# A fused block matmul and GELU on eight cores: two units stored early through ACT's queue, two loads moved to SP's queue

**Profiler page.** How to read it: one execution, slowest core, us unless ns; L and a number is a source line. 1 busy time by engine, 2 the same in 40 slices (tenths; PEclk the granted TensorE clock), 3 DMA queues, 4 the chain that set the end, 5 groups by cost and what they waited for, 6 DMA issues and landing times.

```text
span 203.5 us, 1190 instructions; the slowest of 8 cores (200.5 to 203.5 us)
## 1 busy us (share of the span) xinstructions
PE 131.8 (65%) x256; PEld 40.7 (20%) x256; DVE 88.6 (44%) x128; ACT 68.5 (34%) x65; POOL 0.2 (0%) x4
## 2 busy tenths in 40 slices
PE   0569999999999999999999999808980000000000
PEld 0223323232322222222222222203220000000000
DVE  0124666666666666666676767602660000000000
ACT  0040246464645454545454545470542000000000
POOL 0000000000000000000000000000000000000000
PEclk9999999999999999999999999975997555555555
DMA  4999999999999999999999999999999999999995
GB/s 122 286 312 307 345 345 319 336 320 343 339 326 348 328 340 343 319 338 372 406 341 353 349 295 220 328 336 355 415 353 350 350 343 349 348 360 348 355 355 220
DMA packets 6486, 67.24 MB, mean 330 GB/s; under 512 B 720, under 2 KB 848, under 8 KB 1104
## 3 DMA queue, kind: packets, MB, share of 16 engines
q1 hardware_dynamic: 6048, 63.97, 92.8%
q10 hardware_dynamic: 432, 3.21, 5.0%
HBM read 33.62 MB, written 33.55 MB: 330 GB/s over the span
## 4 chain that ended last, share of the span: by engine, by line
PE 57%; DMA 14%; issue 3%; DVE 1%; ACT 1%; SPq 0%; DVEq 0%; ACTq 0%
PE products L133 53%; DMA places<-x 14%; PE parked L133 4%; DVE places L144 1%; ACT places L158 1%; SPq L115 0%; DVEq L142 0%; ACTq L156 0%
## 5 line engine op out<-in xcount | busy, mean ns | idle before, releaser
L133 PE MATMUL products<-places,weights 128*128 128x512 f32 x240 | 119.5, 620 | 11.3 <-DMA places<-x 6.6
L144 DVE TENSOR_TENSOR places<-products,places 128x512 f32<-128x512 f32 x120 | 83.0, 692 | 47.6 <-PE products L133 47.6
L158 ACT ACTIVATE places<-places 128x1024 f32<-128x1024 f32 x60 | 63.4, 1057 | 73.7 <-DVE places L144 73.7
L133 PEld LDWEIGHTS products<-places,weights 128*128 128x128 f32 x240 | 36.5, 190 | 94.2 <-issue 94.2
L133 PE MATMUL parked<-places,weights 128*128 128x512 f32 x12 | 8.6, 879 | 1.8 <-DMA places<-x 1.7
L133 PE MATMUL products<-head,weights 128*128 128x512 f32 x4 | 3.8, 1094 | 7.3 <-DMA weights<-wc 7.3
L144 DVE TENSOR_TENSOR parked<-parked,places 128x512 f32<-128x512 f32 x6 | 4.2, 700 | 6.2 <-PE parked L133 6.2
L144 DVE TENSOR_TENSOR head<-products,head 128x512 f32<-128x512 f32 x2 | 1.4, 692 | 10.4 <-PE products L133 10.4
L158 ACT ACT_TABLE_LOAD x1 | 1.3, 1283 | 11.9 <-DVE head L144 11.9
L133 PEld LDWEIGHTS parked<-places,weights 128*128 128x128 f32 x12 | 3.1, 275 | 8.1 <-issue 8.1
L158 ACT ACTIVATE places<-parked 128x1024 f32<-128x1024 f32 x3 | 2.8, 1016 | 0.0
## 6 DMA issues: line engine op xcount, KB each, us to landing
out<-places SPq DMA_DIRECT2D x21, 1536.0 KB, 50.2
places<-x SPq DMA_DIRECT2D x19, 1536.0 KB, 47.8
places<-x ACTq DMA_DIRECT2D x2, 1536.0 KB, 18.4
head<-x SPq DMA_DIRECT2D x1, 512.0 KB, 5.5
out<-head SPq DMA_DIRECT2D x1, 512.0 KB, 46.4
weights<-wc ACTq DMA_DIRECT2D x1, 64.0 KB, 6.0
```

The source lines that it names most:

```text
L133: nc.tensor.matmul(product(u, n, first), weights[:, :], cells(u, first, BANK), start=True, stop=True).then_inc(product_ready, 1)
L144: nc.vector.tensor_tensor(total, product(u, n, first), cells(u, first, BANK), ADD).then_inc(sum_ready, 1)
L158: nc.scalar.activation(result(u, first, PIECE), source, GELU).then_inc(gelu_ready, 1)
```

**Timings so far.**

| what | before |
|---|---|
| median of 3 runs | 206.78 us |
| profiled execution, its own time | 205.07 us |
| its span (core 1, the slowest) | 203.5 us |
| spans of the 8 cores | 200.5 to 203.5 us |
| busy: PE, DVE, ACT | 65%, 44%, 34% |
| HBM read, written | 33.62 MB, 33.55 MB |
| mean rate over the span | 330 GB/s |
| DMA packets | 6486, of them 1104 under 8 KB |
| SP's loads, first and last issue | 1.1 and 45.4 us |
| SP's stores, first and last issue | 54.2 and 154.1 us |
| ACT's two loads of units 19 and 20, issue | 120.4 and 126.6 us |

**Task.**

```python
# x: (8, 512, 128, 128) float32; wc: (4, 128, 128) float32
xr = jnp.transpose(x, (0, 2, 3, 1)).reshape(B, H, W, 4, 128)
out = jnp.einsum('bhwij,ijk->bhwik', xr, wc)
out = out.reshape(B, H, W, C).transpose(0, 3, 1, 2)
return jax.nn.gelu(x + out, approximate=False)
```

**Patch.** Units 1 and 2 are no longer stored by SP. ACT issues the store of each piece of 1,024 columns right after its GELU, and in `out` each of these two units lies as three blocks of (128, 1024), which the host puts in order; so their rows in DRAM are 4 KB. SP waits for the three stores of unit 1 and then loads unit 19, likewise unit 2 and 20, before it issues the first of the other stores, which now begin with unit 3.

```diff
+EARLY = (1, 2)
 REFILL = {19: 1, 20: 2}
...
-STORED = [1, 2, 3, HEAD_TILE] + list(range(4, SPARE + 1)) + [PARKED] + list(range(SPARE + 1, UNITS))
-REFILL_BEHIND = {16: 19, 17: 20}
+LATE = [3, HEAD_TILE] + list(range(4, SPARE + 1)) + [PARKED] + list(range(SPARE + 1, UNITS))
...
+PIECES = WIDE // PIECE
...
     def dram(tensor, u):
         block = tensor[C * first_column(u):C * (first_column(u) + width(u))]
+        if tensor is out and u in EARLY:
+            return block.rearrange("(k c n) -> k c n", k=PIECES, c=C)
         return block.rearrange("(c n) -> c n", c=C)
...
             sp.dma_start(cells(SPARE, 0, WIDE), dram(x, SPARE)).then_inc(loaded[SPARE], DMA)
-            for u in STORED:
+            for u, early in REFILL.items():
+                sp.wait_ge(stored[early], PIECES * DMA)
+                sp.dma_start(cells(u, 0, WIDE), dram(x, u)).then_inc(loaded[u], DMA)
+            for u in LATE:
                 sp.wait_ge(gelu_ready, gelus_through(u))
                 sp.dma_start(dram(out, u), result(u, 0, width(u))).then_inc(stored[u], DMA)
-            for u in STORED:
+            for u in EARLY:
+                sp.wait_ge(stored[u], PIECES * DMA)
+            for u in LATE:
                 sp.wait_ge(stored[u], DMA)
...
                     nc.scalar.activation(result(u, first, PIECE), source, GELU).then_inc(gelu_ready, 1)
-                if u in REFILL_BEHIND:
-                    late = REFILL_BEHIND[u]
-                    act.wait_ge(stored[REFILL[late]], DMA)
-                    act.dma_start(cells(late, 0, WIDE), dram(x, late)).then_inc(loaded[late], DMA)
+                    if u in EARLY:
+                        done = gelus_through(u) - PIECES + first // PIECE + 1
+                        act.wait_ge(gelu_ready, done)
+                        act.dma_start(dram(out, u)[first // PIECE], cells(u, first, PIECE)).then_inc(stored[u], DMA)
```

4 lines of the change are left out of this document (3 added, 1 removed).

**Outcome.** Run time went down by 0.64%.

The changed kernel takes 205.00 us (median of 5 runs, 204.86 to 205.3) against 206.78 us (5 runs, 205.77 to 207.1): ratio 0.9936, 95% interval 0.9908 to 0.9964, so 1.3 us less by the ratio and 1.8 us by the medians. The two profiled executions can't show that size: that of before, 205.07 us, was the fastest of its kernel, and that of after took 205.23 us. They show where time moved.

What follows compares the result with a forecast made beforehand. The prediction took the kernel to be bound by its transfers' rate, with no engine setting the end. Its sum was 206.8 - 2.3 + 1.0 + 0.3 = 205.8 us, stated as 205.6 for the slowest core, range 202.8 to 208.8.

Steps and rivals of the forecast that it cites:

- the forecast side: Whole kernel: the change was predicted to make it faster, 205.6 us against 206.8 us before.
- the middle case: Whole kernel: time within 1% of the kernel before, chance 0.48; faster by over 1% had 0.34, slower 0.18.
- TensorE's 6.6 us wait for a late unit: TensorE's late wait for unit 19: hidden behind queued stores, so removing its 6.6 us is worth nothing.
- The term removed: Two late loads among the stores on ACT's queue: 0.80 MB lost on core 1, so 2.3 us saved.
- The term added: Early stores of 3.1 MB beside the loads: 1.0 us for short rows plus 0.3 us for mixing.
- short rows: Early stores in 4 KB rows: 32 more packets for each of 16 engines, 0.03 us each, 1 us in all.
- mixing: Early stores among the loads: nothing to 1 us, 0.3 us in the sum, since short rows take a smaller turn.
- The start and the tail: Both ends of the kernel: as they were; early stores from about 18 us, other stores some 9 us later.
- The slowest core: Core 1, slowest before: it also suffered most from the dip, so 205.6 us was said instead of 205.8.

**Why the prediction was right, and where its sum was not.**

**The main cause.** The kernel is bound by its transfers, and what the change alters is where transfers of one direction stand among those of the other. Such a mixed stretch makes the kernel longer. The change trades a costly late one, two loads of 1.57 MB among the stores, for a cheaper early one, the stores of two units among the loads. Four kernels on a second chip show both terms:

| loads and stores mixed | kernel | time | before beside it | ratio |
|---|---|---|---|---|
| never | all loads first, the same bytes (two units are overwritten before they are stored, so their results are left out) | 206.24 us | 208.92 | 0.987 (0.9836 to 0.9905) |
| early only | the change | 207.93 us | 208.92 | 0.9954 (0.9928 to 0.998) |
| late only | before | 208.92 us | | 1 |
| early and late | early stores with the late loads kept | 210.55 us | 208.58 | 1.0076 (1.0049 to 1.0104) |

The late stretch costs 2.7 us (208.92 - 206.24) in a kernel without the early one, and the early one 1.7 us (207.93 - 206.24) in a kernel without the late one. In a kernel that has both, the late one costs 2.6 us by the medians (210.55 - 207.97, the change timed together with that run) and 2.1 us by the ratios (1.0076 - 0.9973), the early one 2.0 us (210.55 - 208.58) and 1.6 us. So the late one costs 2.1 to 2.7 us and the early one 1.6 to 2.0 us. Their difference, always taken by one measure, is the gain: 1.0 and 0.6 us by the ratios on that chip, 1.3 us (0.9936, 0.9908 to 0.9964) on the first.

**The total.** I predicted 205.6 us; it is 205.00 us, inside the range of 202.8 to 208.8 and on the forecast side. By the ratio, 0.64% less, it is in the middle case, within 1%, which had the largest chance.

**What bounds it.** Right. I said that only the transfers' rate counts and that TensorE's 6.6 us wait for a late unit is worth nothing. In a kernel that made TensorE wait 28.7 us in one piece for a late unit, by loading the two late units through SP's queue, the time was 208.97 us against 208.58, ratio 1.0013 (0.9986 to 1.0039).

**The term removed, -2.3 us.** Right in kind and in size: 2.1 to 2.7 us. I had worked it out from the profile before, 226, 330 and 396 GB/s over 8, 12 and 10 us against 351 with stores alone. To read all three windows and not only the first was needed: the 226 alone gives (351 - 226) x 8 us = 1.0 MB, and 0.45 MB of it comes back in the window of 396.

**The term added, +1.3 us.** The size was near (1.6 to 2.0 us), but its make-up was the step that failed. I put 1.0 us on short rows, 0.03 us for each of 32 more packets on every engine, and 0.3 us on mixing, since I held that short rows take a smaller turn among the loads. With the early stores in full rows of 12 KB instead of 4 KB the kernel took 208.56 us (ratio 0.998, 0.9959 to 1.0001), and the change beside it 207.97 (0.9973): no gain from fewer packets, and no loss from longer rows. The cost belongs to the mixing. That the sum came out near was luck in this term: the 0.03 us, which no row had priced, happened to fill the place of a cost that the profile before did show in the late stretch, and that I had not carried over to the early one. That price carried over whole would have been too much, though: 2.3 us less 2.3 us is no gain, and 0.6 to 1.3 us were measured.

**The start and the tail.** I let the early stores begin at about 18 us; the first is issued at 24.9 us, behind unit 1's first GELU. I said that the other stores would begin some 9 us later. The peak in the line of rates, where loads give way to stores, moved from about 92 to 102 us to about 112 to 122 us, some 20 us: two loads and the stores of two units, 6.3 MB, now lie ahead of it, and I had counted only half. Nothing shows that this cost anything: TensorE is through by 149 us and the stores run at 350 to 354 GB/s from there on.

**The slowest core.** I expected the metric to gain a bit more than the mean. It did. On the second chip the mean of the cores' spans fell from 205.46 to 205.15 us (32 and 12 executions), the longest from 207.14 to 206.57, and the difference between neighbouring cores (0 and 1, 2 and 3, and so on) from 2.0 to 1.3 us. By the mean span of the cores the four kernels of the table give 1.5 and 1.6 us for the early stretch and 2.0 and 1.9 us for the late one, so that a gain of 0.3 to 0.5 us is in the transfers of every core, and the rest comes to the slowest core as neighbours end closer together. In the profile before, from 119 to 127 us, such neighbours moved 284 and 226, 244 and 296, 295 and 232, 240 and 269 GB/s. Two cores share one HBM domain of about 716 GB/s, half for each when both stream, says the Trainium skill (HBM Reference, Specifications (TRN2)); this trace agrees in the stretch of stores alone, where every core moves 351 to 353 GB/s, and the loads here stay under that, at 341 to 346 from 60 to 96 us.

**One queue or two.** The late loads cost the same in SP's queue as in ACT's (1.0013), so that it was ACT that issued them is not the cause. The Trainium skill (DMA: Bandwidth & Descriptors, Issuing engines are not separate DMA queues) says that transfers of all issuing engines run on the same 16 DMA engines, and that a second issuer saves only issue time; the ratio agrees. For the early stores it is less plain: in SP's queue they took 211.5 us, 3.5 us over the change, but SP then also stood 23.1 us before it could issue the last loads. So the queue was not tested alone there.

**What stays open.** Why a mixed stretch costs time was not shown: the DMA share is 1.00 or more in the slow windows, so the engines are occupied and their packets take longer, but no run tells HBM from the engines. Nor is it that the rate is low just while packets of both kinds are moving. In the kernel before, core 1 moves 226 GB/s from 119 to 127 us, but the first packet of the two late loads is recorded at 126.4 us. In the change the rate is as before up to 60 us, and 0.5 MB are lost from 60 to 95 us, about half of them behind the last early store, which ends at 65 to 69 us. The four kernels price each stretch as a whole, and nothing finer. Nor is it shown why the late stretch costs 0.6 to 1.0 us more than the early one. The profiled executions, 205.07 and 205.23 us, are too near each other to show the gain; it rests on the medians.

**What to carry to other kernels.**

In a kernel bound by transfers on all cores, let all loads go ahead of all stores as far as the buffers allow, and price each stretch that must mix them by its own windows, with those before and behind it; a change that moves such a stretch has a price on both sides of its sum. Here two units of one direction among the other cost 1.6 to 2.0 us early and 2.1 to 2.7 us late, of some 208 us. Leave the length of rows and the choice of queue out of the sum until a run prices them, and give the final waits the order in which the transfers land.

**What the runs showed of the hardware that was not expected.**

- In the kernel with all loads first, final waits in the wrong order cost 1.6 us by the medians and 1.8 us by the ratios: 207.85 us (0.9957) when SP waited first for the two stores that land last, 206.24 us (0.987) in the order of landing. Behind the first wait an 8 KB load of instructions then came about 2 us after the last data, on every core.
- The loss of a stretch does not coincide with its packets: with two units' stores among the loads from 26 to 69 us the rate was unchanged up to 60 us (333 GB/s), and fell from 341 to 327 GB/s from 60 to 96 us.
- Rows of 4 KB and of 12 KB for 3.1 MB of early stores can't be told apart: ratios 0.9973 and 0.998.
- Where loads end and stores begin, the rate rises for some 10 us: 391 and 380 GB/s in two slices against some 350 in the stretch of stores alone behind them. Where loads come in again among stores it falls, to 226 to 296 GB/s by core over 8 us in the kernel before.
- Early stores in the loads' own queue cost 3.5 us more than through ACT's, with the rate at 286 against 325 GB/s for 36 us on one core. How much of it is the queue was not settled.
